# Expert weights read in place for the first four chunks, one load moved, and the result planes waited for one by one

## The edit

For chunks 0 to 3, `up` reads W1 straight from `wts`, at an address that comes from a register, and SyncE copies nothing for them. The ring serves the chunks from the fifth on, and the first four copies into it wait for nothing. `reload(0)` is asked for with the thirteenth chunk, behind its W1. `b1s` and `wb2` now share one semaphore for each of the six buffers, for which ScalarE and VectorE wait; TensorE waits for the W1 alone. In the last stage each of the two planes has its own semaphore: VectorE starts on the first plane when that one has landed, GpSimd asks for the planes of the second group only when the first plane of the first group has landed, and SyncE waits for the second plane of the first group. Two small semaphores are merged into one.

```diff
--- before.py
+++ after.py
@@ -246,7 +246,7 @@
         ps = ctx.enter_context(nc.psum_tensor("ps", [128, 8, 512], fp32))
 
         s_src, s_dst, s_pad, s_const, s_chain = (sem(n) for n in ("s_src", "s_dst", "s_pad", "s_const", "s_chain"))
-        s_z, s_z16, s_x, s_w = sem("s_z"), sem("s_z16"), sem("s_x"), sem("s_w")
+        s_z, s_x, s_w = sem("s_z"), sem("s_x"), sem("s_w")
         s_ends, s_endsT, s_first, s_firstT, s_firstE = (sem(n) for n in ("s_ends", "s_endsT", "s_first", "s_firstT", "s_firstE"))
         s_s1, s_sign, s_sorted, s_keys = sem("s_s1"), sem("s_sign"), sem("s_sorted"), sem("s_keys")
         s_run, s_runT, s_rb, s_rbT, s_rounds = (sem(n) for n in ("s_run", "s_runT", "s_rb", "s_rbT", "s_rounds"))
@@ -276,7 +276,7 @@
         s_b1r, s_b1T, s_erow = sem("s_b1r"), sem("s_b1T"), sem("s_erow")
 
         s_xld = [sem(f"s_xld{u}") for u in range(XR)]
-        s_wb = [sem(f"s_wb{u}") for u in range(WB)]
+        s_bias = [sem(f"s_bias{u}") for u in range(WB)]
         s_ct, s_xh, s_xl, s_l1, s_hs, s_hh, s_hl, s_ffn, s_eo = (
             sem(n) for n in ("s_ct", "s_xh", "s_xl", "s_l1", "s_hs", "s_hh", "s_hl", "s_ffn", "s_eo"))
 
@@ -288,7 +288,7 @@
         s_store = [sem(f"s_store{u}") for u in range(LR)]
         s_ups = [sem(f"s_ups{u}") for u in range(UR)]
 
-        s_ob = [sem(f"s_ob{h}") for h in range(2)]
+        s_ob = [[sem(f"s_ob{h}{k}") for k in range(2)] for h in range(2)]
         s_sqr, s_y, s_v3, s_std3, s_sh3, s_norm, s_fin, s_xb = (
             sem(n) for n in ("s_sqr", "s_y", "s_v3", "s_std3", "s_sh3", "s_norm", "s_fin", "s_xb"))
         block = ctx.enter_context(nc.Block())
@@ -325,7 +325,7 @@
             P.iota(thr[:, :], pattern=[[-256, NT]], base=1 - 2 * BIAS - 256, channel_multiplier=0,
                    allow_small_or_imprecise_dtypes=True).then_inc(s_const, 1)
             P.memset(x_sb[:, NT - 1, :], 0.0).then_inc(s_z, 1)
-            P.memset(zeros, 0.0).then_inc(s_z16, 1)
+            P.memset(zeros, 0.0).then_inc(s_z, 1)
             pool.wait_ge(s_const, 6)
             P.affine_select(out=ident[:, :], in_=ident[:, :], compare_op=ALU.not_equal, fill=1.0,
                             base=0, pattern=[[-1, 128]], channel_multiplier=1).then_inc(s_const, 1)
@@ -409,15 +409,17 @@
             for u in range(LR):
                 pool.wait_ge(s_store[u], 16 * len(range(u, NCH, LR)))
             for g in range(NT // GR):
+                if g == 1:
+                    pool.wait_ge(s_ob[0][0], 16)
                 if g >= 2:
                     pool.wait_ge(s_y, (g - 1) * 2 * GR)
                 full = GR if g < NT // GR - 1 else GR - 1
                 for k in range(2):
                     row = k * NT * NP + g * GR * NP
                     pool.dma_start(ob[g % 2][k][:, 0:full, :], o_d[row:row + full * NP, :].rearrange("(t p) f -> p t f", p=NP)
-                                   ).then_inc(s_ob[g % 2], 16)
+                                   ).then_inc(s_ob[g % 2][k], 16)
                     if full < GR:
-                        pool.dma_start(ob[g % 2][k][0:LAST, full, :], o_d[row + full * NP:row + full * NP + LAST, :]).then_inc(s_ob[g % 2], 16)
+                        pool.dma_start(ob[g % 2][k][0:LAST, full, :], o_d[row + full * NP:row + full * NP + LAST, :]).then_inc(s_ob[g % 2][k], 16)
 
 
         @block.sync
@@ -440,7 +442,7 @@
             sp.dma_start(gw[:, :, :], gate_w.rearrange("(a p) e -> p a e", p=128)).then_inc(s_gw, 16)
             sp.dma_start(gb[:, :], gate_b.rearrange("(a n) -> a n", a=1).to_broadcast([NP, X])).then_inc(s_gw, 16)
             sp.dma_start(eb1q[:, :], eb1.rearrange("e (c n) -> (e c) n", c=128 // X)).then_inc(s_eb1, 16)
-            sp.wait_ge(s_z16, 1)
+            sp.wait_ge(s_z, 2)
             sp.dma_start(y_d[NT * NP:, :], zeros.bitcast(fp16)).then_inc(s_ypad, 16)
 
             for t in range(NT):
@@ -525,22 +527,24 @@
             words = expert_words(mybir.EngineType.SP)
             sp.wait_ge(s_wlo, X)
             sp.wait_ge(s_parked, 16)
-            reload(0)
             for j in range(NCH):
                 this = expert(words, j, nc.sync)
                 if j >= UR:
-                    sp.wait_ge(s_l1, 2 * HA + (j - UR + 1) * HA)
-                sp.dma_start(ups[j % UR], wts[:, DS(this, 1), 0:2 * UPS].rearrange("p e n -> p (e n)")).then_inc(s_ups[j % UR], 16)
+                    if j >= 2 * UR:
+                        sp.wait_ge(s_l1, 2 * HA + (j - UR + 1) * HA)
+                    sp.dma_start(ups[j % UR], wts[:, DS(this, 1), 0:2 * UPS].rearrange("p e n -> p (e n)")).then_inc(s_ups[j % UR], 16)
+                if j == 3 * UR:
+                    reload(0)
                 if j >= WB:
                     sp.wait_ge(s_hh, 2 * (j - WB + 1))
-                sp.dma_start(b1s[:, j % WB, :], b1T[:, DS(this * HA, HA)]).then_inc(s_ups[j % UR], 16)
+                sp.dma_start(b1s[:, j % WB, :], b1T[:, DS(this * HA, HA)]).then_inc(s_bias[j % WB], 16)
                 if j >= WB:
                     sp.wait_ge(s_eo, j - WB + 1 + LR)
-                sp.dma_start(wb2[j % WB], eb2[DS(this, 1), :].to_broadcast([128, F])).then_inc(s_wb[j % WB], 16)
+                sp.dma_start(wb2[j % WB], eb2[DS(this, 1), :].to_broadcast([128, F])).then_inc(s_bias[j % WB], 16)
 
             sp.wait_ge(s_ffn, NCH + 2)
             reload(1)
-            sp.wait_ge(s_ob[0], 32)
+            sp.wait_ge(s_ob[0][1], 16)
             reload(2)
             for g in range(3, NT // GR):
                 sp.wait_ge(s_y, (g - 2) * 2 * GR)
@@ -946,7 +950,7 @@
 
             def result(j, u, turn):
                 dve.wait_ge(s_ffn, j + 1 + 2)
-                dve.wait_ge(s_wb[j % WB], j // WB * 16 + 16)
+                dve.wait_ge(s_bias[j % WB], j // WB * 32 + 32)
                 if not (isinstance(turn, int) and turn == 0):
                     dve.wait_ge(s_store[u], turn * 16)
                 V.scalar_tensor_tensor(eo[:, u, :], ps[:, 4 + u % 2, F:2 * F], back[:, 1:2], wb2[j % WB],
@@ -971,10 +975,12 @@
 
                 cols = slice(g * GR, (g + 1) * GR)
                 dve.wait_ge(s_back[g % 4], g // 4 * 32 + 32)
-                dve.wait_ge(s_ob[g % 2], g // 2 * 32 + 32 + (32 if g == NT // GR - 1 else 0))
+                landed = g // 2 * 16 + (32 if g == NT // GR - 1 else 16)
+                dve.wait_ge(s_ob[g % 2][0], landed)
                 for u in range(GR):
                     V.scalar_tensor_tensor(own[g][0][:, u, :], ob[g % 2][0][:, u, :], share[:, 0, g * GR + u:g * GR + u + 1],
                                            own[g][0][:, u, :], ALU.mult, ALU.add).then_inc(s_y, 1)
+                dve.wait_ge(s_ob[g % 2][1], landed)
                 for u in range(GR):
                     dve.wait_ge(s_y, g * 2 * GR + u + 1)
                     V.scalar_tensor_tensor(own[g][0][:, u, :], ob[g % 2][1][:, u, :], share[:, 1, g * GR + u:g * GR + u + 1],
@@ -1148,6 +1154,7 @@
 
 
                 act.wait_ge(s_ffn, j + 1)
+                act.wait_ge(s_bias[j % WB], j // WB * 32 + 32)
                 for m in range(2):
                     act.wait_ge(s_l1, j * HA + 2 * m + 2 + 2 * HA)
                     act.wait_ge(s_hl, 2 * j + m + 1)
@@ -1351,14 +1358,16 @@
 
             PARTS = ((0, 0), (0, 1), (1, 0))
 
-            def up(j, u):
+            def up(j, u, e):
                 pe.wait_ge(s_xl, j + 1)
-                pe.wait_ge(s_ups[j % UR], j // UR * 32 + 32)
+                if j >= UR:
+                    pe.wait_ge(s_ups[j % UR], j // UR * 16)
+                held_ = ups[j % UR] if j >= UR else wts[:, DS(e, 1), 0:2 * UPS].rearrange("p e n -> p (e n)")
                 for m in range(HA):
                     steps = [(a, w, x) for a in range(FH) for w, x in PARTS]
                     for n, (a, w, x) in enumerate(steps):
                         last = T.matmul(ps[:, 2 + 4 * u + m // 2, (m % 2) * 128:(m % 2 + 1) * 128],
-                                        ups[j % UR][:, w * UPS + a * EH + m * 128:w * UPS + a * EH + (m + 1) * 128],
+                                        held_[:, w * UPS + a * EH + m * 128:w * UPS + a * EH + (m + 1) * 128],
                                         xT[:, u, x, a, :], start=n == 0, stop=n == len(steps) - 1)
                     last.then_inc(s_l1, 1)
 
@@ -1379,10 +1388,9 @@
                 if j >= 0 and j + 2 < NCH:
                     chunk_T(j + 2)
                 if j + 1 < NCH:
-                    up(j + 1, (j + 1) % 2)
+                    up(j + 1, (j + 1) % 2, expert(words, j + 1, nc.tensor) if j + 1 < UR else None)
                 if j >= 0:
-                    this = expert(words, j, nc.tensor)
-                    down(j, j % 2, this)
+                    down(j, j % 2, expert(words, j, nc.tensor))
 
 
 _INS = ['x', 'src', 'dst', 'L0_gnn_W1', 'L0_gnn_b1', 'L0_gnn_W2', 'L0_gnn_b2', 'L0_ffn_gate_w', 'L0_ffn_gate_b',
```

## The computation

```python
# x: 6250 x 256 float32, 200000 edges, 16 experts, 2 per row, hidden size 512
x = x + gnn(_layernorm(x), src, dst, W1, b1, W2, b2)
xn = _layernorm(x)
gate_logits = xn @ gate_w + gate_b
topk_vals, topk_idx = jax.lax.top_k(gate_logits, 2)
topk_w = jax.nn.softmax(topk_vals, axis=-1)
h = relu(einsum('bsh,ehf->bsef', xn, w1) + b1)
expert_out = einsum('bsef,efh->bseh', h, w2) + b2
moe = sum(topk_w[..., None] * take(expert_out, topk_idx), axis=2)
y = xn + moe
x = x + (y - mu) / sqrt(var + EPS) * gamma + beta
```

## The kernel as it stood

| | |
|---|---|
| median time | 1555.71 us (1552.61 to 1556.92) |
| the profiled execution, its own time | 1557.32 us |
| span in the profile | 1555.6 us |
| TensorE busy | 1184.7 us (76%) |
| VectorE busy | 1189.9 us (76%) |
| ScalarE busy | 994.8 us (64%) |
| GpSimd busy | 599.9 us (39%) |
| expert stage, first product to the last scatter's landing | 1127.89 to 1462.2 us |

### Its profile

How to read it: one execution, slowest core, us unless ns; L and a number is a source line. 1 busy time by engine, 2 the same in 40 slices (tenths; PEclk the granted TensorE clock), 3 DMA queues, 4 the chain that set the end, 5 groups by cost and what they waited for, 6 DMA issues and landing times.

```text
span 1555.6 us, 31637 instructions
## 1 busy us (share of the span) xinstructions
PE 1184.7 (76%) x9827; PEld 798.6 (51%) x9827; DVE 1189.9 (76%) x2024; ACT 994.8 (64%) x2086; POOL 599.9 (39%) x561
## 2 busy tenths in 40 slices
PE   3048309999999999999999997703099999999300
PEld 2035205555555555555555557703088888888200
DVE  7999978777777677777776654499778888888497
ACT  6637775666666666666666666007578888888375
POOL 2000009443344333444443201701057777777310
PEclk8569758999999999999999995557599999999755
DMA  8012351111111111011101101627899999999797
GB/s 238 0 34 82 96 167 57 42 32 38 40 41 41 41 40 36 23 41 40 41 28 41 32 0 35 211 93 236 295 308 320 324 323 322 320 323 323 240 357 257
DMA packets 144598, 216.17 MB, mean 139 GB/s; under 512 B 29876, under 2 KB 110283, under 8 KB 144404
## 3 DMA queue, kind: packets, MB, share of 16 engines
q1 hardware_dynamic: 127242, 168.11, 32.4%
q0 software_dynamic: 15936, 45.91, 9.4%
q10 hardware_dynamic: 1330, 1.05, 0.4%
HBM read 114.07 MB, written 41.46 MB: 100 GB/s over the span
## 4 chain that ended last, share of the span: by engine, by line
PE 70%; DVE 21%; DMA 5%; ACT 2%; issue 1%; SPq 1%; POOL 0%; ACTq 0%; DVEq 0%; POOLq 0%
PE ps L1269 35%; PE ps L1360 10%; PE ps L1372 9%; PE ps L1259 9%; DVE keys L663 4%; DVE keys L662 4%; PE ps L1306 2%; PE ps L1299 2%; PE ps L1349 2%; DVE stats L638 1%; DMA arena<-xb_d 1%; ACT arena L1145 1%; DVE arena L689 1%; DVE arena L976 1%; DVE arena L980 1%
## 5 line engine op out<-in xcount | busy, mean ns | idle before, releaser
L1269 PE MATMUL ps<-arena 128*128 128x512 f16 x2548 | 655.3, 380 | 0.0
L1100 ACT ACTIVATE arena<-ps 128x512 f16<-128x512 f32 x637 | 379.3, 596 | 235.2 <-PE ps L1259 232.3
L739 DVE TENSOR_TENSOR arena<-kp,arena 128x1664 f16<-128x1664 f16 x196 | 225.5, 1151 | 121.1 <-PE ps L1259 65.3
L1269 PEld LDWEIGHTS ps<-arena 128*128 128x128 f16 x2548 | 223.0, 98 | 151.7 <-issue 1.4
L1259 PEld LDWEIGHTS ps<-arena 128*128 128x128 f16 x2548 | 196.3, 98 | 146.4 <-DVE arena L739 4.1
L1259 PE MATMUL ps<-arena 128*128 128x128 f16 x2548 | 247.0, 220 | 3.8 <-DVE arena L739 3.8
L739 DVE TENSOR_TENSOR arena<-listed,arena 128x1664 f16<-128x1664 f16 x196 | 231.9, 1183 | 0.0
L1155 ACT ACTIVATE arena<-ps,b1s,back 128x128 f32<-128x128 f32 x452 | 180.3, 449 | 66.4 <-DVE arena L945 41.2
L393 POOL DMA_INDIRECT xr<-yn_d,token x113 | 130.5, 1155 | 142.1 <-DVE target L916 74.8
L1360 PE MATMUL ps<-arena,keys 128*128 128x128 f16 x2712 | 172.3, 221 | 9.3 <-DMA b1s<-arena 9.3
L1360 PEld LDWEIGHTS ps<-arena,keys 128*128 128x128 f16 x2712 | 162.5, 99 | 12.3 <-issue 9.7
(11 more groups left out here) (263 smaller groups left out, 1588.1 us busy)
## 6 DMA issues: line engine op xcount, KB each, us to landing
keys<-arena SPq DMA_DIRECT2D x113, 512.0 KB
keys<-in_L_ffn_w_dram SPq DMA_DIRECT2D x44, 512.0 KB, 3.7
arena<-in_L_ffn_b_dram SPq DMA_DIRECT2D x113, 128.0 KB
arena<-y_d SPq DMA_DIRECT2D x101, 128.0 KB, 2.4
arena<-in_L_ffn_w_dram SPq DMA_DIRECT2D x16, 512.0 KB, 9.9
y_d<-arena SPq DMA_DIRECT2D x49, 128.0 KB, 1.8
yn_d<-arena SPq DMA_DIRECT2D x1, 6272.0 KB, 20.0
xb_d<-arena SPq DMA_DIRECT2D x1, 6272.0 KB, 19.9
```

The lines of the kernel that those rows point to most:

```text
L739: last = V.tensor_tensor(hot[:, part, :].rearrange("p g (v w) -> p g v w", w=4), values.rearrange("p (g v w) -> p g v w", g=1, w=4).to_bro ...
L1100: A.activation(aT[:, g, :], ps[:, (u * NG + g) % 3, :], ACT.Copy).then_inc(s_at, 1)
L1269: last = T.matmul(ps[:, 3 + u, :], aT[:, g, j * 128:(j + 1) * 128], yk[:, g * 4 + j, :], start=g == j == 0, stop=g == NG - 1 and j == 3)
```

## Measured

The kernel needs nearly the same time, 0.25% less.

The changed kernel takes 1549.4 us, against 1553.45 us for the kernel before when both are run twenty times: a ratio of 0.9975, interval 0.9966 to 0.9985, or 4.05 us (2.3 to 5.3). It is faster, clear of noise, by a quarter of a per cent. The first three runs of before had given 1555.71.

What follows compares the result with a forecast made beforehand. It took transfers to hold TensorE at the expert stage's head, then TensorE busy without a gap to 1450, so the head's gain is kept. Sum: 1555.7 - 8.7 + 1 + 1 = 1549.0 us, between 1543.5 and 1555.0.

Steps and rivals of the forecast that it cites:

- The head: At the expert stage's start, the first product no longer waits behind the rows and first W1 copy; 8.7 us leave the path.
- the bias: At the expert stage's start, the chunk's bias is asked for first and ScalarE needs it only half a product later.
- In-place addresses, 1 us: In the first four chunks' up products, weight addresses taken from a register cost 1 us, an estimate.
- The rows inside the stage, 1 us: At the thirteenth chunk, the 1.8 MB asked for there cost 1 us; 5.8 us of DMA work, ring some 10 us ahead.
- The last stage, zero: In the last stage, mixing starts 3 to 4 us sooner, but VectorE waits later for xb_d rows instead; counted zero.

## Review

### Why the prediction came near in the time and missed in one term

The prediction gave 1549.0 us and the kernel takes 1549.4, but part of that is luck: two errors cancel. It started from 1555.7 us, and the kernel before measured 1553.45 over more runs, 2.3 less. The predicted gain was 6.7 us, the measured one is 4.05 (2.3 to 5.3), 2.7 less. Of its outcomes faster was the likeliest (0.66); a quarter of a per cent counts as the same (0.28).

- **The head: right, but for the bias.** It said that the first product waits behind the 1.8 MB of rows and the first W1 copy, and that 8.7 us leave the path. From the first transposes to the first product it was 10.36 us and is 1.74, so 8.6 us left. Moving the rows alone frees 7.2 of these (the first product 3.15 us after the transposes with every chunk copied), and reading in place the last 1.4. What did not hold is that ScalarE needs the bias late enough not to wait for it. Since `b1s` and `wb2` share a semaphore, ScalarE waited 6.02 us for `wb2` and started 2.49 us after the first product for 1.53 before, and the chain of waits at the head runs through `wb2`.

- **In-place addresses, 1 us: right in size, its source not separated.** The gain shrank by 0.76 us over the first chunks (8.62 to 7.86). With all chunks read in place a step (from one chunk to the next) took 3.21 us for 2.87, and the kernel 1582.1 us in its one run, so four chunks would cost 1.4 us (an estimate). But the 0.76 also holds ScalarE's wait for `wb2` and a clock that rose sooner (the second product took 1.86 us at a granted clock of 1.00, before 2.69 us at 0.50). The 1.34 us that the prediction took for a product is the part of it on the chain of waits; the timeline has 1.50.

- **The rows inside the stage, 1 us: this is the step that failed.** It argued that 5.8 us of transfer would fit, with DMA at 0.93 and a ring about 10 us ahead. It cost 4.3 us by the medians: with a seventh of the rows the kernel took 1545.1 us instead of 1549.4. By the ratios it is 3.7. In the profiles the steps of the fourteenth and fifteenth product lost 2.0 us in one execution, 4.3 in another with the same expert stage, and nothing with a seventh of the rows. In the second, 2.4 us were the wait and most of the rest the clock, which fell to half behind it. Two things had been left out of the 10 us. SyncE issues in order, and the next W1 copy went out 6.04 us after the one before (4.00 with a seventh of the rows), the bias transfer of 2 KB alone holding the queue for 2.33 us; by the ring it could have gone out 3.3 us sooner, when the tenth product ended at 1142.34. Then it took 8.52 us to land, with DMA at 1.02. Together that is 11.8 us, and TensorE had work for 10.4, until 1152.78. The Trainium skill says on its page "DMA: Bandwidth & Descriptors", section "Queues, rings and completion order", that on each DMA engine the descriptors of a queue are consumed in ring order; the trace agrees: this copy landed 8.52 us after its issue with the rows queued ahead, and with every chunk copied and no rows ahead the first product, which needs such a copy, could start 3.15 us after the copy was issued. The second case also had less traffic around it, a DMA share of 0.68 for 1.02.

- **The last stage, zero: right.** It held that waiting for one plane instead of both starts the mixing of the results 3 to 4 us sooner, and that later waits for rows take this back. The first mixing starts 2.7 us sooner after the last scatter, and the stretch to the end stays at 99.4 us (99.5 before), since a new wait of 3.17 us for the residual rows takes it back. With the last stage put back as it was the stretch is 99.3 us. The timing by itself does not settle it: undone, the kernel took 1550.97 us, 1.6 more by the medians, with intervals that overlap. The profiles put that difference at the fourteenth product, whose wait varies between executions of the same expert stage.

**Main cause.** 8.6 us are won at the head, about 0.8 lost over the first chunks read in place and 2.0 to 4.3 where the rows now stand, and nothing in the last stage: 3.5 to 5.8 us, measured 4.05. The rows were on the path before, ahead of the first product, and they still are for part of their length, at the fourteenth. Neither part alone did as well. With the rows ahead and four chunks in place the kernel took 1550.8 us, since ScalarE then waited for the bias and TensorE stood still for 5.06 us (its interval overlaps with the changed kernel's). With the rows moved and nothing in place it took 1553.07, no better than before, because SyncE asked for the copy ahead of the rows 4.7 us later than in the changed kernel, and TensorE lost 8.5 us there.

What the rows cost by their place depends on the form. Asked for at once, it is their bytes: the same two transfers with a seventh of them cost nothing. In seven portions with every third chunk the kernel took 1549.96 us, and with an eighth of the bytes still 1549.47, with DMA at 0.90 to 0.93. There the bytes are not the main part, and the fourteen issues in SyncE's queue are the likely cause: SyncE paused for 0.6 us in 120, for 5.8 in the changed kernel. This is argued and not shown, since with a seventh of the rows at once it paused for 0.4 us and TensorE lost nothing. The delay reached TensorE by two ways, late W1 copies and late `wb2`, for which ScalarE waited 10.1 us in eight waits (6.4 us in seven with an eighth of the bytes). Two things were not tried: a semaphore of its own for `b1s`, so that ScalarE waits for nothing that it does not read, and asking for the rows on another engine's queue. Why SyncE is held so differently by one issue (0.4 to 2.4 us) was not settled.

### What to carry to other kernels

A load that leaves the head of a stage has to find room where it goes: check the issuing engine's queue there as well as the DMA share. A ring's lead is the time from when a copy may be issued to when it is needed; what the issuer is late and the landing behind everything queued ahead have to fit into it, here 3.3 and 8.5 us into 10.4. Two loads that share a semaphore make every reader wait for the later one. And where transfers bound a stage, an earlier first start on a compute engine comes back as a later wait. Profiles of two kernels are best aligned at the start of the changed stage: here 6.2 of 12.2 us of difference lay before it.

### What the runs showed of the hardware

- SyncE was held 0.49 us by most issues of the 2 KB bias, but right behind the 1.8 MB inside the stage by 2.33, 1.56 and 1.56 us in three profiles, and by 0.57 behind a seventh of them. Size alone does not do it: at the head of the kernel before the same issue behind the same rows and a W1 copy took 0.62 us, and single issues of up to 1.85 us stand in its loaded stage with no rows near. With no W1 copies at all (DMA at 0.45) the 128 KB `wb2` took 0.36 us in the median instead of 0.95.
- 24 matmuls of 128x128 with weights at an address from a register took 1.50 to 1.86 us at full clock, 1.58 on average for 1.50 from the ring, and a whole step 3.21 us instead of 2.87 (in one run, in which no W1 was copied).
- The granted clock stayed at 1.00 behind a wait of 1.54 us (the next 24 matmuls took 1.50 us), but was at half some 1.3 us after TensorE had resumed from one of 2.42 (8 matmuls took 2.77 us for 1.46), and at half behind waits of 5.06 and 5.62. Behind the longest 24 matmuls took 2.72 us, and 2.2 us more were lost so.
